# Decay sums of a gated delta-rule layer: from TensorE products to broadcast DMA, and the convolution's carry from PSUM

## Chip, cores and metric

One Trainium2 chip, eight NeuronCores. Each core runs the same program on its own half of one of four sequences; the metric is the device time of the slowest core in microseconds. No core talks to another. All times of one instruction below are from the profiled execution of the kernel before, on its slowest core (core 5).

## What is computed

The input is `x` of shape (4, 1024, 256). A gated delta-rule attention layer with 16 key heads and 32 value heads (two value heads per key head) is followed by a residual and a layer norm, then by a mixture of eight experts (top 2 of 8) with a residual and a layer norm. Cut to what the change touches:

```python
mixed = x @ W_qkv                                    # then a causal depthwise conv of 4 taps, then silu
q, k, v = split(silu(conv4(mixed)))
beta = sigmoid(x @ W_b)
g = -exp(A_log) * softplus(x @ W_a + dt_bias)        # one decay per token and value head
def step(S, (q, k, v, g, beta)):                     # per head, over the tokens
    S = S * exp(g)
    delta = (v - k @ S) * beta
    S = S + outer(k, delta)
    return S, q @ S
x = layernorm(x + project(gated(o, silu(x @ W_z))))
x = layernorm(x + moe(x))
```

The kernel works in chunks of 128 tokens. Inside a chunk it needs, for each value head, the 128 x 128 matrix exp(sum of g between token j and token i) * beta_j for j <= i, and zero elsewhere. Before the exponential these sums are the "decay sums" of the title.

## The kernel before, in words

Core c handles 1024 rows: 512 that lie ahead of its own half (kind PRE; zeros for the first half of a sequence) and its own 512 (kind OWN). Three phases follow one another: `build_prepare` (transposes of x, the projections for beta and g, constants; to about 35 us), `build_attention` (to about 980 us), `build_moe`.

In attention a **block** g is one key head and one kind, so there are 32 blocks; each has 4 chunks and 2 value heads, 8 units of 128 x 128. The work of a block is cut into named parts, and every engine runs its parts in an order written out by hand: the lists `FIRST` (the first blocks), `ORDER` (one regular round, repeated for rounds 3 to 14; a round is one key head, two blocks, about 55.8 us) and `LAST`. `run_pipeline` walks the list of an engine and calls the part's function; all engines are in order, and every hand-over is a semaphore. A name such as `B_q3/0:1` is part B_q3 of the even (0) block, one round behind (1). There is no scheduler: what the lists say is what each queue gets.

The parts that matter here:

- `A_p0..3` (key, query, two value projections): six 512-column matmuls into one of three banks (`project`), ScalarE's copy with the newest tap (`newest_tap`), VectorE's three other taps (`convolve`, L1390). The query is not needed in PRE blocks, where only its last 4 columns are projected. A PRE block leaves the last three columns of each projection for its OWN block: ScalarE copies them to `tail` (L1182), and VectorE's taps in the OWN block come in pairs, 509 to 511 columns from the bank and 1 to 3 from `tail`.
- `A_s*` tanh and gating, `A_t*` transposes to tokens, `A_n*` norms, `A_b*` transposes back.
- `S_0`, `S_1` and `D_0`, `D_1`: the decay sums. GpSimd spreads g of 4 units over 512 columns in two parts (`spread_decays`, L1614), TensorE multiplies them by a triangle and adds -30000 above the diagonal (`decay_sums`, L960 and L962: three 512-column matmuls in the one "front" bank), ScalarE takes four exponentials with log beta as bias (`decays`, L1249), once for each half of the block. VectorE multiplies the result with the key products (`key_matrix`, L1425, part `B_kk`) and, in OWN blocks, the query products (`B_qk`). There is one `decay` tile.
- `B_q0..5`, `B_x0..5`: six doubling steps of a triangular inverse (L1001, L1013, L1019 on TensorE; `mask_level`, L1452, on VectorE for four of them; L1271 and L1276 on ScalarE).
- `L_*` (PRE) and `F_*` (OWN): the recurrence over chunks: `ks` (L1034, then `value_residual`, L1473, on VectorE), `w0`, `bw` (`residual`, L1488), `cw` (`correct`, L1497), `sw` (`update_state`, L1515). `O_*`: outputs (`outputs`, L1527) and output projection. These share two PSUM banks in turn: a product may start only when the reader of the product two places before it in TensorE's list is done (`c_reader`).
- SP's queue loads the weights of coming heads, waiting for the split of the ones before (`load_weights`, L857) and the output weights (`load_w_o`, L861).

In the first rounds TensorE has filler transposes (`CLOCK_FILL`, L1137) at fixed places in its list.

## Time and profile before

| | |
|---|---|
| runs of the kernel before | 1143.03, 1141.75, 1142.85 us; median 1142.85 |
| profiled execution | span 1141.1 us from first to last instruction, its own device time not shown apart; the three runs lie 0.7 to 1.9 us above this span |
| cores | 1134.1 to 1141.1 us, granted TensorE clock 0.987 to 0.993 |
| PE busy | 1100.0 us, 96% |
| DVE (VectorE) busy | 882.5 us, 77% |
| ACT (ScalarE) busy | 878.5 us, 77% |
| POOL (GpSimd) busy | 629.8 us, 55% |
| DMA | 33.10 MB, 29 GB/s in the mean; the SP queue's packets take 9.0% of 16 engines |

A timeline row gives the start (us), the duration from the first instruction's start to the last one's end, engine, line of the program, operation, output<-input, and how many instructions are merged; in brackets the engine's idle time ahead of it and what ended it. A matmul's end is modelled: rows of TensorE overlap, and its real pace is read from start to start. The windows view gives for a stretch each engine's busy time and, in parentheses, its instructions.

### The profile page before, as it was taken

To read this page: it belongs to the slowest core of one execution; us is meant where nothing else is said; L and a number is where in the kernel's file an instruction comes from. 1 tells how busy PE (TensorE), PEld (TensorE's weight loads), DVE (VectorE), ACT (ScalarE), POOL (GpSimd) and SP (SyncE) were. 2 spreads that over 40 slices of the span, in tenths; PEclk is the share of its full clock that TensorE was granted. 3 is DMA by queue.
4 is the path that set the end of the run, shared out by engine and by line. 5 is a ranking of instruction groups with operands and counts; after the bars stand their busy time and mean duration, and the time that the engine had idled before them with its cause. 6 is when DMAs were issued, how large, how long until landed. Compare 5 with 4: busy or idle time off the path is not lost. (4 is left out here: it accounts for less than half of the span.)

```text
span 1141.1 us, 30124 instructions; the slowest of 8 cores (1134.1 to 1141.1 us)
## 1 busy us (share of the span) xinstructions
PE 1100.0 (96%) x10633; PEld 977.6 (86%) x10633; DVE 882.5 (77%) x1957; ACT 878.5 (77%) x2369; POOL 629.8 (55%) x695
## 2 busy tenths in 40 slices
PE   8799999999999999999999999999999998799997
PEld 8677888989898989898988889898988887688887
DVE  2778889898989898989888988888888864444445
ACT  3399898989898989898989898998988863244441
POOL 3245456565655555555656565656555542278762
PEclk8899999999999999999999999999999999999999
DMA  2100000000000000000000000001000020133200
GB/s 73 47 6 20 16 6 18 27 20 21 20 20 20 25 16 25 16 24 16 25 16 26 15 25 16 25 15 30 11 11 12 10 76 1 50 117 125 98 1 19
DMA packets 38561, 33.10 MB, mean 29 GB/s; under 512 B 5264, under 2 KB 34192, under 8 KB 38416
## 3 DMA queue, kind: packets, MB, share of 16 engines
q1 hardware_dynamic: 37440, 31.08, 9.0%
q8 instruction: 89, 1.46, 0.5%
q14 instruction: 56, 0.46, 0.1%
q10 hardware_dynamic: 976, 0.10, 0.1%
HBM read 30.65 MB, written 0.52 MB: 27 GB/s over the span
## 5 line engine op out<-in xcount | busy, mean ns | idle before, releaser
L1390 DVE SCALAR_TENSOR_TENSOR at_conv<-bank,conv_w,at_conv 128x511 f32<-128x511 f32 x336 | 250.0, 744 | 5.0 <-ACT at_tail L1182 1.6
L660 PE MATMUL bank<-x_s,w_s 128*128 128x512 f32 (+1 forms) x768 | 197.0, 390 | 0.9 <-PEq L328 0.9
L660 PEld LDWEIGHTS bank<-x_s,w_s 128*128 128x128 f32 x768 | 131.9, 190 | 22.0 <-issue 1.1
L1614 POOL TENSOR_SCALAR_AFFINE_SELECT at_spread<-tab_g 128x1024 fp32r<-128x1024 f32 x64 | 76.1, 1188 | 61.3 <-PE bank L962 47.5
L1452 DVE TENSOR_TENSOR at_x_l<-bank,level_mask 128x512 f16<-128x512 f32 x128 | 88.0, 687 | 26.0 <-PE bank L1001 25.1
L1045 PE MATMUL bank<-at_resid_r,at_inv_t 128*128 128x128 f32 x512 | 104.7, 290 | 3.2 <-ACT at_resid_r L1301 1.6
L1271 ACT ACTIVATE at_inv<-bank 128x512 f16<-128x512 f32 x160 | 97.5, 610 | 11.7 <-PE bank L1019 9.6
L1629 POOL TENSOR_SCALAR_AFFINE_SELECT at_b_t<-at_b_t 128x1024 f32<-128x1024 f32 x32 | 40.0, 1251 | 117.3 <-DVE at_b_t L1425 117.3
L1653 POOL TENSOR_TENSOR at_k_dec<-at_k_tok,at_last_decay 128x256 f32<-128x256 f32 x112 | 68.4, 613 | 65.4 <-PE bank L1045 65.2
L1276 ACT ACTIVATE at_inv_h<-bank 128x512 f16<-128x512 f32 x160 | 97.6, 610 | 0.0
L1178 ACT ACTIVATE at_conv<-bank,conv_w 128x512 f32<-128x512 f32 x112 | 79.1, 706 | 19.8 <-PE bank L660 14.1
L1045 PEld LDWEIGHTS bank<-at_resid_r,at_inv_t 128*128 128x128 f32 x512 | 81.2, 190 | 13.1 <-DVE at_resid_r L1488 4.6
L1045 PE MATMUL bank<-at_w_val,at_b_t 128*128 128x128 f32 x512 | 81.4, 286 | 2.4 <-DVE at_o_tok L1527 1.5
L1001 PEld LDWEIGHTS bank<-at_inv,at_b_h 128*128 128x128 f16 x1536 | 62.5, 98 | 23.9 <-issue 9.9
L1401 DVE SCALAR_TENSOR_TENSOR at_silu<-at_silu,at_conv 128x512 f32<-128x512 f32 x112 | 79.9, 724 | 2.5 <-ACT at_silu L1191 2.4
L1013 PE MATMUL bank<-at_inv_h,at_x_l 128*128 128x64 f16 x1536 | 77.7, 193 | 3.0 <-DVE at_x_l L1452 2.6
L1497 DVE TENSOR_TENSOR at_w_val<-at_w_val,bank 128x256 f32<-128x256 f32 x128 | 53.5, 418 | 34.4 <-PE bank L1045 32.0
L1001 PE MATMUL bank<-at_inv,at_b_h 128*128 128x64 f16 x1536 | 77.4, 193 | 2.0 <-ACT at_inv L1262 1.2
L1637 POOL TENSOR_TENSOR at_inv_h<-at_b_t,pair_mask 128x1024 f16<-128x1024 f32 x32 | 77.5, 2423 | 2.5
L1788 PE MATMUL bank<-moe_xT,moe_w_s 128*128 128x512 f32 x336 | 77.7, 390 | 0.1
L1249 ACT ACTIVATE at_decay<-bank,tab_b 128x128 f32<-128x128 f32 x256 | 75.1, 409 | 2.6 <-PE bank L962 2.3
L1045 PE MATMUL bank<-at_w_val,at_k_dec 128*128 128x128 f32 x448 | 74.7, 289 | 2.4 <-DVE at_w_val L1497 0.8
(200 smaller groups left out, 3100.3 us busy)
## 6 DMA issues: line engine op xcount, KB each, us to landing
w_raw<-in_w_proj SPq DMA_DIRECT2D x60, 128.0 KB, 2.5
moe_w_raw<-in_w SPq DMA_DIRECT2D x14, 512.0 KB, 5.3
at_w_o<-in_w_out SPq DMA_DIRECT2D x16, 256.0 KB, 3.3
w_raw<-in_w_proj SPq DMA_DIRECT2D x15, 256.0 KB, 3.1
moe_wo_raw<-in_wo SPq DMA_DIRECT2D x7, 512.0 KB, 6.4
w_raw_first<-in_w SPq DMA_DIRECT2D x2, 512.0 KB, 5.9
w_raw<-in_w_proj SPq DMA_DIRECT2D x1, 768.0 KB, 10.4
pre_x_pre<-in_x SPq DMA_DIRECT2D x1, 512.0 KB, 4.4
```

The costliest lines, as they stand in the source:

```text
L660: last = nc.tensor.matmul(out, w_s[:, a, kt, j * P:(j + 1) * P], x_s[:, b, kt, cols], start=(n == 0), stop=(n == KT * 3 - 1))
L1001: last = mm(bank_b[0][:, u * P // 2:(u + 1) * P // 2], b_h[:, g % 2, u, :], even_blocks(inv[:, g % 2, u, :], s), start=True, stop=True)
L1013: last = mm(bank_b[1][:, u * P // 2:(u + 1) * P // 2], x_l[l][:, u, :], odd_blocks(inv_h[:, g % 2, u, :], s), start=True, stop=True)
L1045: last = mm(c_bank(name, on)[:, h * P:(h + 1) * P], lhs_of(on, h), rhs[:, on.kind, h, :], start=True, stop=True)
L1178: last = copy(conv[:, j % 2], bank[:], ACT.Copy, scale=conv_w[:, g // KINDS, tap:tap + 1])
L1271: copy(even_blocks(inv[:, g % 2], s), bank_b[0][:].rearrange(shaped, u=UNITS, s=s), ACT.Copy).then_inc(inv_ready[l].sem, 1)
L1276: copy(odd_blocks(new, s), bank_b[1][:].rearrange(shaped, u=UNITS, s=s), ACT.Copy).then_inc(inv_t_ready[l].sem, 1)
L1390: tap = nc.vector.scalar_tensor_tensor(rows, ahead, weight, rows, ALU.mult, ALU.add)
L1401: nc.vector.scalar_tensor_tensor(silu[:, j % 2], silu[:, j % 2], 1.0, conv[:, j % 2], ALU.add, ALU.mult).then_inc(silu_done[j], 1)
L1452: nc.vector.tensor_tensor(even_blocks(x_l[l][:], s), bank_b[0][:].rearrange("p (u k s) -> p u k s", u=UNITS, s=s), mask.to_broadcast([P, U ...
L1637: nc.gpsimd.tensor_tensor(inv_h[:, g % 2], b_t[:, g % SLOTS], consts["pair_mask"][:].unsqueeze(1).to_broadcast([P, UNITS, P]), ALU.mult).t ...
L1788: last = mm(psum[2 * (m % 2) + w][:], w_of(e, a, w, kt)[:, m * P:(m + 1) * P], xT[:, x, kt, :], start=(n == 0), stop=(n == 3 * KT - 1))
```

## The change

1. The cumulated g of every chunk, which the preparation computes already for other tables, is copied (`g_sums`), turned so that a row holds 128 tokens, and stored to DRAM once (`g_store`, 128 KB). SP loads for each block a 4 KB row (8 units of 128 sums), repeated on all 128 partitions (512 KB), into one of three `decay` slots. GpSimd puts -1e9 above the diagonal in place (`S_0`; `S_1` is gone), ScalarE takes the same eight exponentials, now from SBUF and in place, with log beta minus the row's own sum as bias. `D_0` and `D_1` are gone from TensorE's lists.
2. `tail` is gone, and ScalarE's copies with it. VectorE forms, in a PRE block, the three columns that the taps of the OWN block would take from it (`carry`), straight from the bank: three more small instructions per projection. The OWN block adds them with its first, 3-column instruction; its other taps are three. The query's PRE projection is read by VectorE alone, `A_p1/0:0`.
3. The lists lose the removed parts, `A_p1` of PRE blocks moves from ScalarE's to VectorE's lists; nothing else in them moves. The fillers stay.

```diff
-FRONT_BANK_USES = ["D_0", "D_1", "B_kk", "B_qk", "B_t2"]
+FRONT_BANK_USES = ["B_kk", "B_qk", "B_t2"]
...
-            wait(act, decay_sum[p], g + 1)
-            wait(act, kk_scaled, g)
-            wait(act, m_ready, g // KINDS)
-            wait(act, last_ready, g)
+            wait(act, decay_masked, g + 1)
...
-                        last = copy(decay[:, u, :], front[:, i * P:(i + 1) * P], ACT.Exp,
-                                    bias=tab_b[:, g // KINDS, c, u % REP:u % REP + 1])
+                        rows = decay[:, g % DECAY_SLOTS, u, :]
+                        last = copy(rows, rows, ACT.Exp, bias=tab_b[:, g // KINDS, c, u % REP:u % REP + 1])
...
+            def load_decay(g):
+                wait(sp, kk_scaled, g - DECAY_SLOTS + 1)
+                wait(sp, m_ready, (g - DECAY_SLOTS + 1) // KINDS)
+                wait(sp, last_ready, g - DECAY_SLOTS + 1)
+                head, kind = g // KINDS, g % KINDS
+                rows = g_store[kind, head].rearrange("c h i -> (c h i)")
+                sp.dma_start(flat(decay[:, g % DECAY_SLOTS]), rows.unsqueeze(0).to_broadcast([P, UNITS * P])
+                             ).then_inc(decay_loaded[g % DECAY_SLOTS], 16)
...
+            sp.wait_ge(g_stored, 16)
+            load_decay(0)
             load_weights(1, range(PROJ))
+            load_decay(1)
...
             for head in range(2, HK):
+                if head + 1 < HK:
+                    load_decay(2 * head + 2)
+                    load_decay(2 * head + 3)
                 if head + 2 < HK:
                     load_weights(head + 2, range(PROJ))
                 load_weights(head, [ZP])
                 load_w_o(head)
...
-            def decay_sums(p):
-                    mm(out, consts["ident_h"][:], below[:], start=True, stop=False)
-                    for i in range(2):
-                        last = mm(out, after_r[:], spread[:, i], start=False, stop=(i == 1))
...
+            def mask_decays(g):
+                wait(pool, decay_loaded[g % DECAY_SLOTS], (g // DECAY_SLOTS + 1) * 16)
+                sums = decay[:, g % DECAY_SLOTS]
+                nc.gpsimd.affine_select(out=sums, in_=sums, compare_op=ALU.is_ge, fill=before_first, base=0,
+                                        pattern=[[0, UNITS], [1, P]], channel_multiplier=-1).then_inc(decay_masked, 1)
...
+                    def carry_step(k):
+                        rows = carry[:, j, 0:TAIL - k]
+                        if k == 0:
+                            return nc.vector.tensor_scalar(rows, last, weight(0), None, ALU.mult)
+                        wait(dve, tap_done, carried[j])
+                        return nc.vector.scalar_tensor_tensor(rows, last[:, k:], weight(k), rows, ALU.mult, ALU.add)
...
+                    if g % KINDS == OWN:
+                        nc.vector.scalar_tensor_tensor(out[:, 0:TAIL], bank[:, 0:TAIL], weight(TAIL), carry[:, j, :],
+                                                       ALU.mult, ALU.add).then_inc(tap_done, 1)
```

In the regular round the change moves these rows. **VectorE, end of the last value projection's taps of an OWN block (`A_p3/1:1`), then the outputs of a chunk (`O_qm1/1:1`) and the residual (`F_ks0/0:0`).** Before:

```order
L1390 SCALAR_TENSOR_TENSOR at_conv<-bank,conv_w,at_conv 128x511
L1390 SCALAR_TENSOR_TENSOR at_conv<-at_tail,conv_w,at_conv 128x1
L1390 SCALAR_TENSOR_TENSOR at_conv<-bank,conv_w,at_conv 128x510
L1390 SCALAR_TENSOR_TENSOR at_conv<-at_tail,conv_w,at_conv 128x2
L1390 SCALAR_TENSOR_TENSOR at_conv<-bank,conv_w,at_conv 128x509
L1390 SCALAR_TENSOR_TENSOR at_conv<-at_tail,conv_w,at_conv 128x3
L1527 SCALAR_TENSOR_TENSOR at_o_tok<-bank,tab_c,at_o_tok 128x128 x2
L1473 SCALAR_TENSOR_TENSOR at_resid<-bank,tab_c,at_v_tok 128x128 x2
```

In the changed kernel:

```order
L1410 SCALAR_TENSOR_TENSOR at_conv<-bank,conv_w,at_carry 128x3
L1422 SCALAR_TENSOR_TENSOR at_conv<-bank,conv_w,at_conv 128x511
L1422 SCALAR_TENSOR_TENSOR at_conv<-bank,conv_w,at_conv 128x510
L1422 SCALAR_TENSOR_TENSOR at_conv<-bank,conv_w,at_conv 128x509
L1390 TENSOR_SCALAR at_carry<-bank,conv_w 128x3
L1392 SCALAR_TENSOR_TENSOR at_carry<-bank,conv_w,at_carry 128x2
L1392 SCALAR_TENSOR_TENSOR at_carry<-bank,conv_w,at_carry 128x1
L1565 SCALAR_TENSOR_TENSOR at_o_tok<-bank,tab_c,at_o_tok 128x128 x2
L1511 SCALAR_TENSOR_TENSOR at_resid<-bank,tab_c,at_v_tok 128x128 x2
```

The three instructions of the query's carry now stand between the taps and the outputs.

**VectorE, norm of the keys, then the taps of a value projection of a PRE block, then outputs (`A_n0/0:0`, `A_p3/0:0`, `O_qm0/0:0`).** Before:

```order
L1414 TENSOR_TENSOR at_k_tok<-bank,at_rnorm 128x512
L1390 SCALAR_TENSOR_TENSOR at_conv<-bank,conv_w,at_conv 128x511
L1390 SCALAR_TENSOR_TENSOR at_conv<-bank,conv_w,at_conv 128x510
L1390 SCALAR_TENSOR_TENSOR at_conv<-bank,conv_w,at_conv 128x509
L1527 SCALAR_TENSOR_TENSOR at_o_tok<-bank,tab_c,at_o_tok 128x128 x2
```

In the changed kernel:

```order
L1452 TENSOR_TENSOR at_k_tok<-bank,at_rnorm 128x512
L1422 SCALAR_TENSOR_TENSOR at_conv<-bank,conv_w,at_conv 128x511
L1390 TENSOR_SCALAR at_carry<-bank,conv_w 128x3
L1422 SCALAR_TENSOR_TENSOR at_conv<-bank,conv_w,at_conv 128x510
L1392 SCALAR_TENSOR_TENSOR at_carry<-bank,conv_w,at_carry 128x2
L1392 SCALAR_TENSOR_TENSOR at_carry<-bank,conv_w,at_carry 128x1
L1422 SCALAR_TENSOR_TENSOR at_conv<-bank,conv_w,at_conv 128x509
L1565 SCALAR_TENSOR_TENSOR at_o_tok<-bank,tab_c,at_o_tok 128x128 x2
```

Three small instructions came in; the last tap is behind two that depend on one another.

**TensorE in the same stretch of the round.** Before:

```order
L1045 MATMUL bank<-at_resid_r,at_inv_t 128x128 x2
L960 MATMUL bank<-at_below,ident_h 128x512
L962 MATMUL bank<-at_spread,at_after_r 128x512 x2
L1082 MATMUL bank<-ident,at_o_tok 128x128 x4
L1001 MATMUL bank<-at_inv,at_b_h 128x64 x8
L1045 MATMUL bank<-at_w_val,at_k_dec 128x128 x2
L660 MATMUL bank<-x_s,w_s 128x512 x6
```

In the changed kernel:

```order
L1061 MATMUL bank<-at_resid_r,at_inv_t 128x128 x2
L1098 MATMUL bank<-ident,at_o_tok 128x128 x4
L1017 MATMUL bank<-at_inv,at_b_h 128x64 x8
L1061 MATMUL bank<-at_w_val,at_k_dec 128x128 x2
L675 MATMUL bank<-x_s,w_s 128x512 x6
```

The three matmuls of `D_0` are gone; those of `D_1`, a little later, likewise.

## Rows read from the trace of the kernel before

**Rows 1.** Windows view, two regular rounds: window, length, busy times, clock, DMA share, GB/s.

```profile
448.00:559.80 111.80, 111.04 (x1183) 99.91 (x1181) 98.19 (x221) 100.92 (x285) 66.21 (x76) 1.00 0.07 21
```

**Rows 2.** Timeline of TensorE in one round.

```profile
504.53 0.39 PE L960 MATMUL bank<-at_below,ident_h 128*128 128x512 f16 x1
...
505.22 0.41 PE L1001 MATMUL bank<-at_inv,at_b_h 128*128 128x64 f16 x8
...
525.89 0.39 PE L960 MATMUL bank<-at_below,ident_h 128*128 128x512 f16 x1
...
529.38 0.39 PE L960 MATMUL bank<-at_below,ident_h 128*128 128x512 f16 x1
...
552.01 0.38 PE L960 MATMUL bank<-at_below,ident_h 128*128 128x512 f16 x1
```

**Rows 3.** Timeline of VectorE: from a wait for TensorE to the outputs.

```profile
524.40 0.69 DVE L1452 TENSOR_TENSOR at_x_l<-bank,level_mask 128x512 f16<-128x512 f32 x1 [0.49 <-PE bank L1001]
...
532.59 0.60 DVE L1527 SCALAR_TENSOR_TENSOR at_o_tok<-bank,tab_c,at_o_tok 128x128 f32<-128x128 f32 x2
```

**Rows 4.** Timeline of TensorE behind those outputs.

```profile
532.83 0.40 PE L1001 MATMUL bank<-at_inv,at_b_h 128*128 128x64 f16 x8
533.34 0.67 PE L1034 MATMUL bank<-at_state,at_kT 128*128 128x256 f32 x2
```

**Rows 5.** Timeline of VectorE: taps of a PRE key projection and the residual behind them.

```profile
516.99 2.31 DVE L1390 SCALAR_TENSOR_TENSOR at_conv<-bank,conv_w,at_conv 128x511 f32<-128x511 f32 x3
519.22 0.60 DVE L1473 SCALAR_TENSOR_TENSOR at_resid<-bank,tab_c,at_v_tok 128x128 f32<-128x128 f32 x2
```

**Rows 6.** Timeline of TensorE behind that residual.

```profile
519.96 0.68 PE L1045 MATMUL bank<-at_w_val,at_k_dec 128*128 128x128 f32 x4
```

**Rows 7.** Timeline of VectorE: OWN taps with pairs, then outputs; the wait ahead of them.

```profile
505.51 0.74 DVE L1390 SCALAR_TENSOR_TENSOR at_conv<-bank,conv_w,at_conv 128x511 f32<-128x511 f32 x1
...
507.87 0.60 DVE L1515 SCALAR_TENSOR_TENSOR at_state<-at_state,tab_c,bank 128x128 f32<-128x128 f32 x2
...
510.62 0.21 DVE L1390 SCALAR_TENSOR_TENSOR at_conv<-at_tail,conv_w,at_conv 128x3 f32<-128x3 f32 x1
510.91 0.61 DVE L1527 SCALAR_TENSOR_TENSOR at_o_tok<-bank,tab_c,at_o_tok 128x128 f32<-128x128 f32 x2
...
558.50 0.69 DVE L1452 TENSOR_TENSOR at_x_l<-bank,level_mask 128x512 f16<-128x512 f32 x1 [0.52 <-PE bank L1001]
```

**Rows 8.** Timeline of TensorE behind the outputs of rows 7.

```profile
511.68 0.42 PE L1045 MATMUL bank<-at_resid_r,at_inv_t 128*128 128x128 f32 x2
```

**Rows 9.** Timeline of VectorE in the preparation: two instructions, the second waiting for the first.

```profile
30.65 0.18 DVE L614 TENSOR_SCALAR pre_a_log<-pre_a_log 128x32 f32<-128x32 f32 x1
30.87 0.42 DVE L615 TENSOR_TENSOR pre_g_all<-pre_g_all,pre_a_log 128x256 f32<-128x256 f32 x1
```

**Rows 10.** Timelines of VectorE and TensorE around the fourth decay product.

```profile
552.21 0.69 DVE L1452 TENSOR_TENSOR at_x_l<-bank,level_mask 128x512 f16<-128x512 f32 x1
...
553.30 0.42 PE L1013 MATMUL bank<-at_inv_h,at_x_l 128*128 128x64 f16 x8
```

**Rows 11.** Timelines of ScalarE and TensorE at the start of attention.

```profile
37.91 1.14 ACT L1249 ACTIVATE at_decay<-bank,tab_b 128x128 f32<-128x128 f32 x4 [1.18 <-PE bank L962]
...
43.46 0.60 PE L934 MATMUL bank<-ident,at_silu 128*128 128x128 f32 x4
```

**Rows 12.** DMA view: target, queue, count, KB each, median us to landing.

```profile
pre_x_pre<-in_x SPq DMA_DIRECT2D x1, 512.0 KB, 4.4
acc<-in_x SPq DMA_DIRECT2D x1, 512.0 KB, 7.6
```

**Rows 13.** Timelines of SP's queue and of GpSimd in the round.

```profile
548.35 0.37 SPq L861 DMA_DIRECT2D at_w_o<-in_w_out x1
...
519.06 1.09 POOL L1614 TENSOR_SCALAR_AFFINE_SELECT at_spread<-tab_g 128x1024 fp32r<-128x1024 f32 x1
```

376 lines of the change are left out of this document (193 added, 183 removed).

## The prediction, as made before the changed kernel ran

> **What bounds the kernel now.** I read the windows view first: in two regular rounds TensorE is busy for 111.0 of 111.8 us, VectorE for 98.2, ScalarE for 100.9 [rows 1]. That looks like a kernel set by TensorE alone, with 5.5 us of idle time a round on ScalarE and 6.8 on VectorE. The reader should distrust the first figure: rows of TensorE overlap, so a short wait disappears under the modelled end of the matmul before it. So I then read the timelines of one round side by side, for places where TensorE starts something exactly when another engine has released it.
>
> There are three such places, and all three wait for VectorE.
>
> (a) At 532.83 TensorE starts eight 64-column products, and at 533.34 the next one [rows 4]. The same kind of group takes 0.24 us from start to start elsewhere, so it stood for some 0.27 us. The product at 533.34 (`L_ks0/1:0`) takes the PSUM bank that the outputs two places ahead still hold, and VectorE ends those at 532.59 + 0.60 = 533.19 [rows 3]; 0.15 us later TensorE goes on. VectorE had last waited for TensorE at 524.40 [rows 3], and between the two it has no gap longer than about 0.15 us. So from 524.40 to 533.34 the time is VectorE's.
>
> (b) The residual behind the key's taps ends at 519.22 + 0.60 = 519.82 [rows 5], and the product that takes its bank starts at 519.96 [rows 6], 0.14 us later.
>
> (c) The outputs of `O_qm1/1:1` end at 510.91 + 0.61 = 511.52 [rows 7], and `L_w00/0:0`, which takes their bank, starts at 511.68 [rows 8]. VectorE last waited for TensorE at 558.50, which one round (55.8 us) earlier is 502.7 [rows 7].
>
> **The change part by part.**
>
> TensorE loses 64 groups of three matmuls. At 504.53 the group takes 505.22 - 504.53 = 0.69 us from start to start [rows 2]; 64 x 0.69 = 44.2 us, four groups or 2.76 us a round. What is it worth? The groups at 525.89 and 529.38 [rows 2] lie inside (a): TensorE would come to its bank 1.38 us sooner and wait 1.38 us longer. Worth nothing. The one at 504.53 lies inside (c). Worth nothing. The one at 552.01 [rows 2] has TensorE ahead of a product that also needs VectorE's masked blocks, ready at 552.21 + 0.69 = 552.90 [rows 10]; with 0.15 us for the hand-over it could start at 553.05 in place of 553.30 [rows 10]: worth 0.25 us, at least 0 and at most 0.69.
>
> VectorE gains work at exactly these places. The steps are priced from rows. Three bare taps take 519.22 - 516.99 = 2.23 us [rows 5]; three taps with their three small partners 507.87 - 505.51 = 2.36 us [rows 7]. So a small instruction that stands between two taps is hidden but for the last, 0.13 us. A small one that must wait for the one ahead of it costs 30.87 - 30.65 = 0.22 us [rows 9].
> - PRE projection (three a round): two small instructions stand between taps, but the third waits for the second: + 0.22 us each.
> - OWN projection: one small instruction and a wait for it, then three bare taps: 0.22 + 2.23 = 2.45 against 2.36, + 0.09 each.
> - Query's carry: three small ones in a chain, 0.22 + 0.22 + 0.13 = 0.57 us. VectorE there started the outputs 0.29 us behind its last small tap (510.62 to 510.91 [rows 7]) where 0.13 would do, since ScalarE was late; ScalarE loses its copy of the tail there and I let VectorE use the 0.16: + 0.41 us.
>
> On the path, a round: in (c) two OWN projections and the query's carry, 0.18 + 0.41 = 0.59; in (b) one PRE projection, 0.22; in (a) two, 0.44; the gain at 552.01, -0.25. Sum: **+ 1.00 us a round**. Twelve rounds are regular and one on each side runs nearly the same order: 14 x 1.00 = + 14.0 us.
>
> The other 8 of the 64 groups stand in the first rounds, two of them beside fillers: six x 0.69 = 4.1 us, worth 0 to 4.1; I take 2.
>
> The start has a new chain: sums stored to DRAM, loaded back, masked, and only then the four exponentials, which stand ahead of the first tanh in ScalarE's list. In the trace they start at 37.91 [rows 11]. The new transfer of 512 KB can start when attention does, at 35 us, and behind the store: 35 + 2.2 for the store (an estimate between nothing and the 4.4 of the larger transfer) + 4.4 for a load of 512 KB [rows 12] + 1.1 for the mask [rows 13] = 42.7, which is 4.8 later. Fillers keep TensorE occupied until its first transposes at 43.46 [rows 11] and cover a part. I take + 2; bounds 0 and + 8 (loads of 7.6 [rows 12]).
>
> Costed at nothing: **GpSimd** loses one of two selects of 1.09 us a block [rows 13], and it ends no wait at these places; without its idle time the 35 us would count for us, not against. **ScalarE** loses five small copies a round and the waits for the front bank. **The loads**: SP issues a head's output weights at 548.35 [rows 13] and the next two blocks' sums right behind; GpSimd asks for the first of them one round after 519.06, at 574.9 [rows 13]. That is 26 us for a transfer of at most 7.6 [rows 12]. The weight loads behind them in SP's queue wait in any case for splits of the next round. 16.8 MB more in 1.1 ms is little beside the 33 MB of now.
>
> ScalarE's exponentials now read SBUF where they read PSUM; no row has the same operation from SBUF. It has 5.5 us of idle time a round [rows 1], and I cost it at nothing, at most 0.5 us a round. On this the Trainium skill speaks against the change (VectorE: DVE Perf Modes, section on the TRN2 errata): ScalarE pays 224 fixed cycles from SBUF and 172 from PSUM. As an estimate from that page, 52 cycles x 256 exponentials at 1.2 GHz would be 11 us of ScalarE's time; if none of it were covered the sum would be 11 higher. This stands apart from my sum.
>
> **Sum**: + 14.0 - 2 + 2 = + 14. The profiled execution spans 1141.1 us, so 1155.1 by its own time; the median of the runs lies 1.75 above that span, and 1142.85 + 14 = about **1157**.
>
> **Rivals.**
>
> *TensorE's own time sets every stage.* For it: 111.0 of 111.8 us busy [rows 1]. Then all groups count: -44.2 + 2 = 1100.7. It decides if the hand-overs at 511.68, 519.96 and 533.34 are coincidences, that is, if VectorE could have ended earlier, for example because its list's stalls go with TensorE's. Against it: the stand of 0.27 us ahead of 533.34. A half of it (two of four groups worth their price, VectorE's steps half as dear) would be 14 x (-1.38 + 0.6) = -11, about 1132. Together 0.22. The Trainium skill (Perfetto Trace Analysis, Identifying the Most-Contended Engine) says to work first on the engine with the highest occupancy, which would be this case; the same section warns that matmul busy time is a poor measure of it, which agrees with the stand that rows 3 and 4 show.
>
> *The small steps are nearly hidden.* If VectorE's dependent steps cost 0.13 us and not 0.22, and the group at 552.01 is worth its 0.69: (c) 0 + 0.39 - 0.16 = 0.23, (b) 0.04, (a) 0.09, less 0.69 gives -0.33 a round, -4.6, with the rest 1138; with the gain at 0.25, + 1.5. So 1138 to 1145. Chance 0.13.
>
> *The sums come late.* If SP's queue held them back, GpSimd would stand at its mask, then ScalarE, then VectorE at the key matrix. It decides above 26 us from issue to landing; each us above costs one a round, 10 us above would give 1157 + 14 x 10 = 1297. Nothing in the profile speaks for it, and a late first block is in the sum. Chance 0.05.
>
> **How the numbers follow.** Forecast 0.60, TensorE's time 0.22, hidden steps 0.13, late sums 0.05. The forecast's own range: low, + 0.4 a round and a free start, 14 x 0.4 - 2 = + 4, 1147; high, no gain at 552.01 (1.25) and 0.5 for ScalarE, 14 x 1.75 + 5 = + 29, 1172. The range has to hold 8 in 10: it keeps the 1172 and reaches down over the hidden steps to the half case of the first rival, 1128; the full gain to 1101 and late sums are left out. About 0.2% (2.3 us) is what a measurement of this kernel tells from no change. Faster: 0.22 and most of the lower half of the hidden steps, 0.28. Same: 0.10. Slower: 0.62.
>
> **What the changed profile would show.** The round grows from 55.8 to 56.8 us. TensorE's busy time falls by some 45 us to about 1055 while the span grows; ahead of the products that follow `O_qm0/0:0` and `O_qm1/1:1` it now stands for more than 1 us, released by VectorE's outputs. VectorE's busy time rises by about 20 us or more. Two carry rows lie ahead of the last tap of PRE projections. SP's queue moves 50 MB; the loads land within 8 us and GpSimd's mask never waits for them but in the first block. I am wrong if the round gets shorter than 55.8 us, if TensorE's waits there are released by ScalarE or GpSimd, or if GpSimd's mask waits for a load in the regular rounds.

## The result, and the profile after

The changed kernel took 1186.75 us (median of five, 1174.42 to 1219.51) against 1142.85 before; the ratio is 1.031 (1.021 to 1.041). It is slower, as forecast, but by 44 us and not by 14, and the time lies above the range.

The views below are of the profiled execution of the changed kernel. The cores first.

```profile
core 0: 1168.9 us, clock 0.983
...
core 3: 1158.1 us, clock 0.993
core 4: 1185.0 us, clock 0.963
core 5: 1183.4 us, clock 0.961
core 6: 1163.4 us, clock 0.990
```

Then the windows view of core 4 and of core 3 at the end of the kernel: busy time of PE, PEld, DVE, ACT and POOL with instruction counts, granted clock, DMA share, GB/s.

```profile
1030.00:1180.00 150.00, 149.65 (x763) 133.25 (x762) 62.16 (x129) 53.13 (x76) 87.73 (x49) 0.81 0.17 56
```

```profile
1030.00:1155.00 125.00, 122.25 (x719) 108.53 (x717) 57.14 (x106) 48.66 (x70) 85.26 (x47) 1.00 0.20 66
```

Cores 4 and 5 got 0.81 of the clock for the last 155 us where core 3 got all of it. It cost core 4 about 16 us (from the last issue of output weights, 959.92, to the end 225.1 us, against 209.3 in the same core before). The kernel before loses clock on a pair or a whole die of cores in some of its own executions too (1155.24 us with two cores at a mean clock of 0.967, where 1142.46 was its lowest on that chip), so I don't count this part as the change's, and below the lowest time stands beside a median that such executions raise; whether the change makes them more frequent isn't shown. The lower clock doesn't explain the miss by itself: in the execution of 1174.42 us no core was below 0.984 in the mean, and it is 32 us above before and 2 above the range. The other six cores of the profiled execution took 1158.1 to 1168.9 us where before took 1134.1 to 1141.1. What the change itself costs in the mean of the cores is 27 us, which I read core by core from SP's issues of output weights, one a round:

```profile
213.06 0.39 SPq L874 DMA_DIRECT2D at_w_o<-in_w_out  x1
270.88 0.39 SPq L874 DMA_DIRECT2D at_w_o<-in_w_out  x1
...
950.33 0.38 SPq L874 DMA_DIRECT2D at_w_o<-in_w_out  x1
```

| mean of the cores, us | before | after | more |
|---|---|---|---|
| start to the first of these issues | 211.1 | 218.5 | 7.4 |
| one of the next 11 rounds | 55.79 | 57.56 | 1.77, times 11 = 19.5 |
| from the last issue to the end, core 3 | 207.8 | 207.8 | 0 |

The round behind these 11 is 0.86 us longer than before and the last, shorter one 0.66 us shorter, so these two add 0.2. The cores also lie further apart at the first issue, 213.1 to 224.2 us against 208.6 to 213.4: the slowest core, which sets the time, pays 11 us at the start and not 7.4.

The rounds before are 55.7 to 56.1 long. After they come in two lengths, 57.3 to 57.5 and 57.7 to 57.9. In this part **round** means this mean of 11.

The page, busy time by engine:

```profile
PE 1101.0 (93%) x10445; PEld 970.1 (82%) x10445; DVE 902.0 (76%) x2017; ACT 882.1 (74%) x2306; POOL 594.7 (50%) x661
```

PE did not fall to 1055: on core 4 the lower clock at the end stretches it. On core 3, at full clock there, it fell by 20 us (1076.5 against 1096.4 before) where 44 us of work are gone; the modelled ends, which stretch into a wait, hide the rest. What TensorE waits for, from 225 to 820 us, is plainer (total us, times, longest):

```profile
PE bank L1050 <- DVE at_o_tok L1565: 8.5, 10, 0.9
PE bank L1017 <- ACT at_inv L1273: 5.3, 10, 0.5
PE bank L1061 <- DVE at_o_tok L1565: 5.0, 11, 0.5
PE bank L1061 <- DVE at_resid L1511: 2.6, 10, 0.3
PE bank L965 <- DVE at_silu L1439: 2.4, 7, 0.4
```

The first, third and fourth lines are the forecast's places (a), (c) and (b), once a round each. VectorE at (c), its timeline (start, duration):

```profile
525.90 2.32 DVE L1422 SCALAR_TENSOR_TENSOR at_conv<-bank,conv_w,at_conv 128x511 f32<-128x511 f32 x3
528.13 0.21 DVE L1390 TENSOR_SCALAR at_carry<-bank,conv_w 128x3 f32<-128x3 f32 x1
528.38 0.47 DVE L1392 SCALAR_TENSOR_TENSOR at_carry<-bank,conv_w,at_carry 128x2 f32<-128x2 f32 x2
528.77 0.60 DVE L1565 SCALAR_TENSOR_TENSOR at_o_tok<-bank,tab_c,at_o_tok 128x128 f32<-128x128 f32 x2
```

TensorE behind these outputs, which stood at [rows 8] without a wait that the view showed:

```profile
529.52 0.41 PE L1061 MATMUL bank<-at_resid_r,at_inv_t 128*128 128x128 f32 x2 [0.45 <-DVE at_o_tok L1565]
```

The query's carry takes 528.77 - 528.13 = 0.64 us. At (b), VectorE:

```profile
534.82 0.74 DVE L1422 SCALAR_TENSOR_TENSOR at_conv<-bank,conv_w,at_conv 128x511 f32<-128x511 f32 x1
...
535.61 0.74 DVE L1422 SCALAR_TENSOR_TENSOR at_conv<-bank,conv_w,at_conv 128x510 f32<-128x510 f32 x1
536.26 0.53 DVE L1392 SCALAR_TENSOR_TENSOR at_carry<-bank,conv_w,at_carry 128x2 f32<-128x2 f32 x2
536.71 0.74 DVE L1422 SCALAR_TENSOR_TENSOR at_conv<-bank,conv_w,at_conv 128x509 f32<-128x509 f32 x1
537.37 0.60 DVE L1511 SCALAR_TENSOR_TENSOR at_resid<-bank,tab_c,at_v_tok 128x128 f32<-128x128 f32 x2
```

A PRE projection now takes 537.37 - 534.82 = 2.55 us where [rows 5] had 2.23: + 0.32, of which the two dependent steps (536.26 to 536.71) are most. With the two projections ahead of (a), the outputs there end at 551.40 + 0.60, and TensorE goes on at 552.15, after a wait of 0.85. Laid over the round before, product for product, TensorE's starts ahead of (c) are 17.14 us apart (510.55 and 527.69), behind it 17.84 (511.68 at [rows 8] and 529.52), behind (b) 18.16 (519.96 at [rows 6] and 538.12), behind (a) 18.81 (533.34 at [rows 4] and 552.15). So (c) adds 0.70 us, (b) 0.32 and (a) 0.65: 1.67 together.

The second length of the rounds comes from a place that the prediction doesn't name. A short round's gating product of VectorE, then a long one's with GpSimd and TensorE around it:

```profile
571.68 0.68 DVE L1439 SCALAR_TENSOR_TENSOR at_silu<-at_silu,at_conv 128x512 f32<-128x512 f32 x1
```

```profile
628.94 0.61 POOL L1682 TENSOR_TENSOR at_k_dec<-at_k_tok,at_last_decay 128x256 f32<-128x256 f32 x1
...
629.03 1.07 DVE L1439 SCALAR_TENSOR_TENSOR at_silu<-at_silu,at_conv 128x512 f32<-128x512 f32 x1
...
630.15 0.66 PE L965 MATMUL bank<-ident,at_silu 128*128 128x128 f32 x4 [0.33 <-DVE at_silu L1439]
```

When GpSimd has started first, by 0.09 us here, VectorE's product takes 1.07 us in place of 0.68, and TensorE waits. This parts the rounds without exception: of the 88 rounds (11 on each of 8 cores) 43 hold a gating product of more than 0.9 us and take 57.71 to 57.86, the other 45 hold none and take 57.32 to 57.48. Before, GpSimd had the second select there (`S_1`), which waited for TensorE and began behind the product.

### The profile page after: what moved, and what is told of

It is laid out like the page before. It is cut to its first block and busy times, and to the rows that moved or that the text cites. A ratio compares the mean times of both kernels' runs of the same rounds, so it can differ in the third digit from the quotient of the medians.

```text
span 1185.0 us, 29684 instructions; the slowest of 8 cores (1158.1 to 1185.0 us)
## 1 busy us (share of the span) xinstructions
PE 1101.0 (93%) x10445; PEld 970.1 (82%) x10445; DVE 902.0 (76%) x2017; ACT 882.1 (74%) x2306; POOL 594.7 (50%) x661
## 5 line engine op out<-in xcount | busy, mean ns | idle before, releaser
L1252 ACT ACTIVATE at_decay<-at_decay,tab_b 128x128 f32<-128x128 f32 x256 | 84.0, 437 | 7.4 <-POOL at_decay L1647 7.1
L1816 PE MATMUL bank<-moe_xT,moe_w_s 128*128 128x512 f32 x336 | 89.4, 433 | 0.0
L1439 DVE SCALAR_TENSOR_TENSOR at_silu<-at_silu,at_conv 128x512 f32<-128x512 f32 x112 | 82.6, 747 | 7.3 <-ACT at_silu L1197 7.3
L1816 PEld LDWEIGHTS bank<-moe_xT,moe_w_s 128*128 128x128 f32 x336 | 72.9, 219 | 14.3
L1050 PE MATMUL bank<-at_state,at_kT 128*128 128x256 f32 x224 | 73.5, 410 | 11.3 <-DVE at_o_tok L1565 10.2
```

The source lines that it names most:

```text
L1252: last = copy(rows, rows, ACT.Exp, bias=tab_b[:, g // KINDS, c, u % REP:u % REP + 1])
L1439: nc.vector.scalar_tensor_tensor(silu[:, j % 2], silu[:, j % 2], 1.0, conv[:, j % 2], ALU.add, ALU.mult).then_inc(silu_done[j], 1)
L1816: last = mm(psum[2 * (m % 2) + w][:], w_of(e, a, w, kt)[:, m * P:(m + 1) * P], xT[:, x, kt, :], start=(n == 0), stop=(n == 3 * KT - 1))
```

## The experiments

The theory at the start: VectorE's small steps at the three hand-overs make the round longer, TensorE's 2.76 us are worth nothing there. Its rivals: the products or their removal matter after all; or the other half of the change (loads, exponentials from SBUF, GpSimd's lost select) costs. Ratios are to the kernel before on the same chip. The round is the finest measure: between the cores of a kernel it differs by 0.02 to 0.33 us, and the clock is 1.00 from 225 to 820 us also where it is low in the last part.

### The two halves apart

**decay_only** is the changed kernel with the convolution as before (`tail`, ScalarE's copies, six VectorE instructions per OWN projection). **carry_only** is the kernel before with VectorE's carry.

> The decay sums come by DMA as in the change, but the convolution's tail scheme of before is kept (ScalarE copies the tail, VectorE's taps in pairs). Theory (the added time of the rounds is VectorE's carry steps, and TensorE's freed time is worth nothing): the regular round is back at 55.5 to 55.8 us; the whole lies 1.5 to 11 us over the kernel before, from the late first blocks alone, 1144 to 1154. Rival 1 (the loads or ScalarE's exponentials from SBUF lengthen the round): the round stays at 57 us or more, 1160 to 1185. Rival 2 (TensorE's freed time counts once VectorE is not loaded with the carry): the round falls to 53.0 to 54.4 us, 1105 to 1125.

> The kernel before with the carry alone: VectorE forms the carry, decay sums stay TensorE's products. Theory: the regular round is 57.3 to 57.5 us (55.76 + 0.72 + 0.30 + 0.65), the start as before, so 1142.85 + 12 x 1.65 = about 1162. Rival (the change's loss comes from the loads or the exponentials): the round is 55.8 to 56.2 us and the whole 1143 to 1148.

| | median, us | ratio | round |
|---|---|---|---|
| decay_only | 1155.2 | 1.012 (1.000 to 1.023) | 56.54 |
| carry_only | 1171.85 (lowest 1163.36) | 1.025 (1.013 to 1.037) | 57.47 |

The carry alone costs 1.68 us a round, nearly the whole's 1.77, as the theory had it. The decay half was to cost nothing (a round of 55.5 to 55.8) and costs 0.75: a miss. VectorE's timeline in decay_only, with GpSimd at work beside it (its 0.61 us product at 499.51):

```profile
499.68 0.98 DVE L1413 SCALAR_TENSOR_TENSOR at_silu<-at_silu,at_conv 128x512 f32<-128x512 f32 x1
...
509.03 0.52 DVE L1402 SCALAR_TENSOR_TENSOR at_conv<-at_tail,conv_w,at_conv 128x1 f32<-128x1 f32 x1
...
510.13 0.20 DVE L1402 SCALAR_TENSOR_TENSOR at_conv<-at_tail,conv_w,at_conv 128x2 f32<-128x2 f32 x1
510.26 0.73 DVE L1402 SCALAR_TENSOR_TENSOR at_conv<-bank,conv_w,at_conv 128x509 f32<-128x509 f32 x1
510.92 0.63 DVE L1402 SCALAR_TENSOR_TENSOR at_conv<-at_tail,conv_w,at_conv 128x3 f32<-128x3 f32 x1
```

Instructions with both inputs in SBUF take 0.3 to 0.4 us more when GpSimd has begun before them (0.11 us before the first and the last of these steps); taps from the bank don't. Over all cores of decay_only, from 225 to 820 us, 167 `tail` steps began with at least 0.25 us of a GpSimd instruction of more than 0.4 us still to come and took 0.52 to 0.63 us, the other 840 at most 0.26; 329 taps from the bank began so and took at most 0.75, as the others. The halves add to 2.43 and the whole costs 1.77; the whole has no `tail` steps that could be held, which may be a part of the difference.

### TensorE's products put back, read by nobody

**ghost**: the changed kernel with the 64 product groups back in their places in TensorE's list, into the front bank, with operands that are at hand.

```diff
+                    mm(front[:], consts["ident_h"][:], below[:].rearrange("p u i -> p (u i)"), start=True, stop=False)
+                    for i in range(2):
+                        mm(front[:], x_s[:, 0, 0, 0:P], x_s[:, 0, i, 0:COLS], start=False, stop=(i == 1))
```

> The changed kernel with 64 groups of three 512-column products put back on TensorE at the places of the removed ones, into the front bank, read by nobody. Theory (TensorE's freed time lies wholly in waits for VectorE): the regular round stays at 57.3 to 57.7 us. Rival (a part of the freed time was a gain that hides a larger loss elsewhere): the round grows by up to 2.76 us, 60 us. Further: if the lower granted clock of a pair of cores in the last 160 us comes with TensorE's idle time in the rounds, it is gone here and the slowest core is about 1168; if not, one pair again lies some 17 us behind the others in about half of the executions.

Median 1171.14 (1169.34 to 1172.65), ratio 1.022 (1.013 to 1.030), round 57.55 to 57.69 by core against 57.56. Adding 2.76 us of TensorE's work a round costs at most 0.13, so in the changed kernel, with VectorE's longer steps, its absence is worth no more than that. What it was worth without these steps, the last experiments ask.

### One step moved, a piece at a time

**step_behind**: the third carry step stands behind the last tap, so a tap lies between it and the second; TensorE's next use of the bank waits for it. **query_later**: in the regular round the query's carry stands behind `B_kk/1:1`, so that (c) comes sooner.

```diff
-                        if back == TAIL and g % KINDS == PRE:
-                            carry_step(back - 1).then_inc(tap_done, 1)
+                            if g % KINDS == PRE:
+                                carry_step(back - 1).then_inc(pre_carried[j], 1)
```

```diff
-        L_sw1/1:1 A_p3/1:1 A_p1/0:0 O_qm1/1:1 F_ks0/0:0 B_kk/1:1 A_s2/1:1 L_bw0/0:0 L_cw0/0:0 F_bw0/0:0 L_sw0/0:0
+        L_sw1/1:1 A_p3/1:1 O_qm1/1:1 F_ks0/0:0 B_kk/1:1 A_p1/0:0 A_s2/1:1 L_bw0/0:0 L_cw0/0:0 F_bw0/0:0 L_sw0/0:0
```

> The changed kernel with the third carry step of PRE projections placed behind the last tap instead of ahead of it, so that each small step stands beside a tap. Theory (VectorE's steps between the last wait for TensorE and the hand-over are paid at full price): the three-tap group falls from 2.55 to 2.36 us, the round from 57.4 by 3 x 0.19 = 0.57 to 56.8 to 56.9 us. Rival (the hand-overs wait for something else): the round stays at 57.3 to 57.7 us.

> The changed kernel with the query's three carry steps behind the key matrix in the regular rounds, not ahead of the outputs. Theory (these steps are paid at (c) at 0.64 us less the 0.16 for which VectorE waited for ScalarE): the wait ahead of L_w00 falls by about 0.5, the round from 57.3 to 57.7 down to 56.8 to 57.2 us, if no collision with GpSimd comes in their place. Rival (VectorE pays for them wherever they stand): the round is unchanged.

step_behind: lowest 1162.54, ratio 1.016 (1.004 to 1.028), rounds of two lengths, 56.79 and 57.17 in the mean. That is 0.58 off each, as expected: three dependent steps at 0.19 us. But 60 of the 88 rounds are now long ones, where 43 were, so the mean round, 57.05, is only 0.51 shorter and above the expected 56.9. query_later: median 1179.7, ratio 1.028 (1.026 to 1.031), rounds 57.5 and 57.9, in the mean 57.73: a miss. The wait at (c) is gone from TensorE's list of waits, but another took its place, since the carry now stands ahead of the gating product:

```profile
PE bank L965 <- DVE at_silu L1439: 11.8, 21, 0.8
```

### The first rounds: late sums, and the clock

**load_early**: the fourth block's sums are loaded ahead of the weights of head 2 (`+ load_decay(3)` in front of the loop). **after_fill**: the changed kernel with idle products as in ghost, but in the first rounds' list alone.

> The changed kernel with the fourth block's sums asked for ahead of the third head's weights in SP's queue, not behind them. Theory (a part of the slow start is this load: GpSimd stands 5.7 to 6.5 us for it): GpSimd's wait of some 6 us at 86 to 94 us is gone, the first regular rounds begin 2 to 5 us sooner (issue of the output weights at 213 to 217 in place of 213 to 224 us), the rounds stay at 57.3 to 57.8 us, the whole is about 1165 where all cores keep their clock. Rival (the start is slow by the first block's chain and by the granted clock alone): the issue stays at 218 us in the mean.

> The changed kernel with the idle products in the first rounds alone. Theory: GpSimd's select of the seventh block's key matrix, at 211.5 us in the mean over the cores of the changed kernel, comes at 208 to 209 us, rounds of 57.3 to 57.8 as before. If the clock that a pair of cores loses in the last 160 us comes from the start, it is kept here; I expect that it does not, and that one pair again loses it in some executions.

load_early's lowest is 1177.14, where before took 1146.45 on that chip, with its start as long as the changed kernel's (first issue at 219.6 us in the mean, 218.5 there). What GpSimd waits for, changed kernel and then load_early, up to 225 us:

```profile
POOL at_decay L1647 <- DMA at_decay<-g_store: 26.0, 2, 19.5
```

```profile
POOL at_decay L1648 <- DMA at_decay<-g_store: 17.8, 1, 17.8
```

The second wait, 6.5 us, went away and nothing came sooner: that block's sums were late but not on the path. The expected gain of 2 to 5 us is a miss. after_fill: 1170.65 (1167.54 to 1171.96), ratio 1.021 (1.011 to 1.031); the seventh key select of GpSimd, which ends the first rounds, comes at 209.5 us in the mean of cores (208 to 209 were expected) where the changed kernel has 211.5 and before 204.0. The windows of core 1 show why, changed kernel first and ghost, which has the same idle products there, second:

```profile
110.00:115.00 5.00, 2.72 (x55) 2.15 (x52) 3.74 (x8) 4.98 (x12) 0.00 (x0) 0.90 0.02 3
115.00:120.00 5.00, 5.00 (x46) 4.88 (x44) 3.16 (x5) 3.39 (x14) 1.35 (x3) 0.50 0.01 2
```

```profile
110.00:115.00 5.00, 4.14 (x61) 2.91 (x59) 3.74 (x8) 4.25 (x11) 0.69 (x1) 1.00 0.02 5
115.00:120.00 5.00, 3.79 (x58) 3.32 (x58) 4.23 (x8) 4.74 (x18) 0.61 (x2) 1.00 0.00 0
```

Without the products TensorE is busy for 2.72 of 5 us from 110 to 115, and in the next 5 us it is at 0.50 of its clock, its lower level of 1.2 GHz; with them it stays at 2.4 GHz. after_fill agrees: its clock is 1.00 in both windows, and in the mean from 60 to 225 us 1.00 on every core, where the changed kernel has 0.97 to 0.99. So 2 of the 7.5 us by which this select is late (211.5 against 204.0) come with the products' removal from the first rounds, and the granted clock is what its windows show changed. Of the rest, carry_only's start shows 2.7 (206.7 against 204.0) and block 0's late exponentials 1.9 (its key select at 51.1 against 49.3).

### GpSimd's select put back, read by nobody

If the decay half costs by GpSimd's changed timing, an idle select at `S_1`'s places should undo it: **decay_pool** is decay_only with one, reading a table and writing a spare tile; **decay_pool_early** adds load_early's edit.

> decay_only with one idle select of GpSimd put back at each place where the second select of before stood (it writes a spare tile and waits for nothing). Theory (the 0.75 us a round of decay_only are VectorE instructions that read only SBUF and are stretched by GpSimd work that now starts 1.5 us sooner): the silu product falls from 0.98 back to 0.68 us, the tail steps from 0.52 and 0.63 to 0.21 us, the round from 56.55 to 55.8 to 56.0 us, the whole to about 1147. Rival 1 (ScalarE's exponentials from SBUF, 4 x 0.1 us a round, are on the path): the round stays at 56.3 us or more. Rival 2 (GpSimd's extra work delays its other work): 56.6 us or more.

> decay_pool and load_early together: decay sums by DMA, the tail scheme of before, GpSimd's idle select, the fourth block's load early. Theory: round 55.8 to 56.0 us, start 1 to 4 us behind before, whole 1144 to 1147, so no gain over before: TensorE's freed 44 us lie in waits for VectorE. Rival (with all the side costs gone some of TensorE's time counts): below 1140.

Both missed: 1172.72 and 1172.46, ratios 1.022 (1.020 to 1.024) and 1.023 (1.019 to 1.027), rounds 57.2 to 57.5, longer than decay_only's 56.54 and not shorter. GpSimd's and VectorE's timelines in decay_pool:

```profile
506.95 1.10 POOL L1620 TENSOR_SCALAR_AFFINE_SELECT at_spare<-tab_b 128x1024 f16<-128x1024 f32 x1
507.17 1.42 DVE L1414 SCALAR_TENSOR_TENSOR at_silu<-at_silu,at_conv 128x512 f32<-128x512 f32 x1
```

and in the kernel before, the same place:

```profile
495.03 0.68 DVE L1401 SCALAR_TENSOR_TENSOR at_silu<-at_silu,at_conv 128x512 f32<-128x512 f32 x1
```

```profile
495.14 1.52 POOL L1614 TENSOR_SCALAR_AFFINE_SELECT at_spread<-tab_g 128x1024 fp32r<-128x1024 f32 x1 [0.24 <-PE bank L962]
```

By these rows not the select but its wait for TensorE's last product had mattered: it put GpSimd 0.11 us behind VectorE, and GpSimd bore the delay (1.52 in place of 1.09 at [rows 13]). Without the wait GpSimd is 0.22 us ahead, and VectorE bears it. The next experiments put this to the test.

### GpSimd kept behind VectorE

**decay_tuned**: decay_only, where in the regular rounds GpSimd's key product waits for VectorE's gating product, and two other parts move out of the OWN taps. **carry_tuned**: the changed kernel with that wait, step_behind's order, and the query's carry between `L_bw0/0:0` and `L_cw0/0:0`. **decay_tuned_fill**: decay_tuned with after_fill's idle products.

```diff
+            def keys_behind_silu(on):
+                if on.c % 4 == 0 and on.head + 2 in REGULAR:
+                    wait(pool, silu_done[QUERY], on.head + 2)
+                decay_keys(on)
```

> decay_only with GpSimd's work moved away from VectorE's instructions that read only SBUF: the key scaling F_key0 waits for the end of the query's silu product, and in GpSimd's regular round L_key0 and the weight split W_2 stand behind B_x4 and B_round. Theory (an SBUF-only instruction of VectorE that starts inside one of GpSimd's is held until that one ends; 0.31 + 0.31 + 0.42 us a round): the silu product is back at 0.68 us, the tail steps at 0.21, the round falls from 56.55 to 55.5 to 55.9 us, cores on an undisturbed clock some 8 us below decay_only's (1142 to 1147). Rival (ScalarE's longer exponentials are what holds the round): the stretched instructions are short again and the round stays above 56.3.

> The changed kernel with all that the experiments blame taken off the hand-overs, the carry still formed by VectorE: third carry step behind the last tap, the query's carry between the residual L_bw0 and the correction L_cw0, where VectorE waits 0.59 us for TensorE, and F_key0 of GpSimd behind the silu product. Theory: 57.56 - 0.57 - 0.50 to 0.64 - 0.15 = 56.2 to 56.35 us a round. Rival (the query's steps cost the same wherever they stand, as when they stood behind the key matrix): 56.8 us or more.

> decay_tuned with idle products of the removed groups' shape put back on TensorE in the first rounds alone. Theory (without them TensorE idles more between 90 and 130 us and its granted clock falls to the lower level for 5 to 15 us): the clock stays at 1.00 there, the key matrices of blocks 2 and 3 are 22.1 us apart and not 23.3 to 24.4, the seventh block's comes 2 us sooner than in decay_tuned; the round is decay_tuned's; 1140 to 1145 in all. Rival: the clock falls all the same, or the products cost what they give.

| | lowest and median, us | ratio | round |
|---|---|---|---|
| decay_tuned | 1145.3, 1155.41 | 1.002 (0.995 to 1.010) | 55.84 |
| carry_tuned | 1150.26, 1163.66 | 1.008 (1.001 to 1.016) | 56.12 |
| decay_tuned_fill | 1145.74, 1146.65 | 1.003 (0.997 to 1.008) | 55.86 |

decay_tuned's round fell by 0.70: nearly all of decay_only's 0.75 was GpSimd's start beside VectorE. None of its `tail` steps and gating products from 225 to 820 us is held any more on any core, and none of carry_tuned's 88 rounds holds a gating product of more than 0.9 us. The exponentials from SBUF, GpSimd's masks and 17 MB more of loads, less what the removed products give, come to 0.05 us a round. carry_tuned's round is 0.08 below the range expected, decay_tuned_fill's lowest 0.7 above its own; its first issue comes at 213.0 us in the mean against decay_tuned's 214.2. And yet no version is faster than before, whose lowest on that chip is 1140.3, though TensorE has 44 us less to do.

### What the 44 us were hiding

The prediction says that VectorE holds the round. If it does so alone, lighter taps must let the saving out. **before_less** and **decay_less** are before and decay_tuned without the middle one of VectorE's three taps and its `tail` partner. **before_both_less** and **decay_both_less** leave that tap out too, and take one exponential of 512 columns for four of 128, with one bias for all. **decay_act_less** is decay_tuned with the merged exponentials alone.

```diff
+                        if back == 2:
+                            continue
```

```diff
-                        last = copy(rows, rows, ACT.Exp, bias=tab_b[:, g // KINDS, c, u % REP:u % REP + 1])
+                    rows = decay[:, g % DECAY_SLOTS, p * HALF:(p + 1) * HALF, :].rearrange("p u i -> p (u i)")
+                    last = copy(rows, rows, ACT.Exp, bias=consts["eps4"][:, 0:1], scale=1e-3)
```

> The kernel before without the convolution's middle tap (leaves out one 510-column instruction of VectorE and its tail partner in each projection, 5 us of VectorE's time a round). Theory (before the change TensorE's own time stands close behind VectorE's hand-overs): the round falls from 55.79 only by the stand of TensorE at the hand-overs, to 55.1 to 55.5 us. Rival (TensorE has much room before the change as well): 54.5 us or less.

> decay_tuned without the same middle tap. Theory (TensorE's 2.76 us a round are real, and hidden only behind VectorE): with VectorE relieved the round falls from 55.83 to 52.5 to 54.0 us, 1.3 us or more below before_less. Rival (TensorE's removed products were covered by something else too, ScalarE's exponentials or the recurrence from chunk to chunk): within 0.5 us of before_less.

> before_less with the same merged exponentials (bias of the first unit for all four), TensorE's products still there. Theory (TensorE's own time is next, right behind): 55.0 to 55.5 us a round, at least 0.7 above decay_both_less. Rival (TensorE has room before the change too): level with decay_both_less.

> decay_less with ScalarE relieved too: each half block's four exponentials are one of 512 columns with a fixed small bias and scale 0.001 (leaves out the middle tap, log beta, the row's own sum and the size of the decays), some 0.65 us of ScalarE's time four times a round. Theory (VectorE and ScalarE stand level ahead of TensorE; relieving one alone shows the other): the round falls from 55.64 to 53.0 to 54.6 us. Rival (a chain from chunk to chunk through all engines sets the round): 55.3 us or more.

> decay_tuned with the merged exponentials alone, all taps kept. Theory (VectorE alone holds the three hand-overs as well as ScalarE did): 55.2 to 55.8 us a round. Rival (ScalarE, not VectorE, is the one that held decay_tuned's round): 54.5 us or less.

| taps, exponentials | with products: ratio, round | without products: ratio, round |
|---|---|---|
| all | before: 1, 55.79 | decay_tuned: 1.002, 55.84 |
| fewer taps | before_less: 0.993 (0.991 to 0.994), 55.67 | decay_less: 0.997 (0.995 to 0.998), 55.64 |
| fewer taps, merged exponentials | before_both_less: 0.992 (0.990 to 0.993), 55.67 | decay_both_less: 0.989 (0.984 to 0.993), 55.06 |
| merged exponentials | | decay_act_less: 1.003 (1.001 to 1.005), 55.93 |

Each row's two rounds differ by what the products are worth, less what the exponentials from SBUF and the loads cost: nothing, nothing, 0.61 us. In the kernel before, both lighter forms stop at 55.67 of 55.79, whatever VectorE and ScalarE are spared. That is TensorE's own time: on no core of either form does the view show TensorE waiting between 225 and 820 us. VectorE is only 0.12 above it. The windows of before_both_less, then decay_both_less:

```profile
272.00:828.00 556.00, 554.08 (x5896) 498.68 (x5893) 441.93 (x989) 489.35 (x1299) 333.43 (x380) 1.00 0.07 21
```

```profile
272.00:828.00 556.00, 544.27 (x5830) 486.80 (x5829) 445.68 (x1004) 492.06 (x1310) 307.53 (x362) 1.00 0.13 40
```

Decay_less, expected at 52.5 to 54.0, shows that ScalarE is as near: its round falls only when the exponentials are merged too. Its exponentials read SBUF, which takes ScalarE longer (below), and no run has fewer taps with single exponentials from PSUM and no products, so that part of this "nothing" is open; in the first row decay_act_less closes it, since merging there gives nothing. The other expectations missed as well: before_less and before_both_less lie above theirs (55.1 to 55.5 and 55.0 to 55.5), decay_both_less between its theory (53.0 to 54.6) and its rival (55.3 or more), decay_act_less 0.13 above its range. With both lighter, 2.76 us less of products still give 0.61 only. TensorE in before_both_less, and then in decay_both_less, from the same product on, with ScalarE's instruction that the latter waits for:

```profile
519.43 0.40 PE L1019 MATMUL bank<-at_x_l,at_inv_h 128*128 128x64 f16 x8
519.66 0.42 PE L1045 MATMUL bank<-at_resid_r,at_inv_t 128*128 128x128 f32 x2
519.92 0.39 PE L960 MATMUL bank<-at_below,ident_h 128*128 128x512 f16 x1
...
521.07 0.41 PE L1001 MATMUL bank<-at_inv,at_b_h 128*128 128x64 f16 x8
```

```profile
513.86 0.40 PE L1036 MATMUL bank<-at_x_l,at_inv_h 128*128 128x64 f16 x8
...
515.51 0.41 PE L1018 MATMUL bank<-at_inv,at_b_h 128*128 128x64 f16 x8 [0.53 <-ACT at_inv L1281]
```

```profile
514.84 0.61 ACT L1281 ACTIVATE at_inv<-bank 128x512 f16<-128x512 f32 x1
```

From the product that ends one doubling level to the one that begins the next takes 521.07 - 519.43 = 1.64 us with a decay product between them, and 515.51 - 513.86 = 1.65 us without. The 0.69 us product lay in the time that the level needs anyway to go through ScalarE and back. That wait is in the changed kernel too, 5.3 us in the list of waits above, once a round. This is one of the four products of a round. Laid over each other on core 3, the two kernels show what the others give: without the product that starts at 498.63 in before_both_less TensorE is 0.27 us ahead for good, without the one at 523.41 0.26, without the one at 545.98 0.07. With nothing at 519.92 that is the 0.61, to rounding. The one at 523.41 gives its full 0.69 at first and loses 0.43 of it 3 us later, again to ScalarE:

```profile
520.53 0.68 PE L1062 MATMUL bank<-at_w_val,at_b_t 128*128 128x128 f32 x4 [0.21 <-ACT at_w_val L1319]
```

## Why the prediction was right or wrong

The direction and the places were right. What failed are mainly three terms of the sum: VectorE's dependent steps were priced too low, GpSimd's changed timing was put at nothing, and the first rounds were taken for a gain of 2 us where they cost. Together they make 27 us out of the forecast's 14.

- **Where TensorE waits**: right at the three hand-overs, which are all waits for VectorE now; ghost shows that the products are worth 0.13 us a round at most in the changed kernel. The reason given was incomplete. VectorE's cover of 0.12 us is thin; behind it stand ScalarE and the doubling's way through it, and it took the last five kernels to see that. One wait for ScalarE (5.3 us) stands in the changed kernel's list too, at a place that the prediction doesn't name. Taking VectorE's load away would hardly have made the products' removal pay: with fewer taps it gives nothing, and with ScalarE lighter too 0.61 us a round. The Trainium skill (Perfetto Trace Analysis, Identifying the Most-Contended Engine) would start from the busiest engine; here that engine lost 44 us of work, and no form that computes the whole layer got faster.
- **The three steps a projection**, the term that was mis-sized: priced at 0.22 us for the exposed one after [rows 9], measured 0.32 for a PRE projection (2.55 against 2.23) and 0.64 less the 0.16 of room for the query's. (c) 0.70 against 0.59, (b) 0.32 against 0.22, (a) 0.65 against 0.44. An estimate from one pair of instructions in the preparation stood for a chain in another place. Step_behind shows the price from the other side: 0.58 off a round of either length for three.
- **The gain of 0.25 at 552.01**: came and didn't last. In the aligned rounds the product at 551.77 stands at 570.64 in the changed kernel, 18.87 us on; the one at 553.30 at 571.82, 18.52 on, so 0.35 nearer. Behind VectorE's gating product, which ends at 571.68 + 0.68, the distance is 18.79 again (554.70 and 573.49): 0.08 is left.
- **GpSimd costed at nothing**: wrong. "It ends no wait at these places" is true of what it hands over, but its removed work moved its other work in time. Held products cost 0.39 us in 43 of the changed kernel's 88 rounds (0.19 of the 1.77); in decay_only they and the held `tail` steps were 0.70 of the 0.75. Two inputs of VectorE in SBUF and a GpSimd instruction begun before it: every held row above is of that form. The Trainium skill (SBUF — State Buffer, Who interferes with whom) states the rule: a VectorE instruction with two SBUF inputs contends with a GpSimd instruction that reads SBUF, and the one that starts first holds the other up. The rows agree, 0.68 to 1.07 and 1.42 us behind it, 1.09 to 1.52 for GpSimd when it comes second. It should have stood among the rivals.
- **Sum of a round**: 1.00 forecast. The short rounds are 57.37 - 55.79 = 1.58 longer (1.67 when the three places are read apart), and the long ones add 0.39 in about half of the rounds, 0.19 in the mean. 14 rounds at 1.00 became 11 at 1.77 and two more that add 0.2; the part behind them costs nothing on a core with its full clock.
- **The first rounds' - 2**: wrong in sign. The removed products cost 2 us by the granted clock, and VectorE's steps 2.7, for which the sum had at most the one round of its fourteen that lies ahead of the regular ones. **The start chain's + 2**: 1.9 measured.
- **ScalarE's exponentials**: each takes 28 ns longer, and the 256 together 8.9 us more of busy time, 35 ns each, by the groups of the page, before and after (below). Next to nothing of it reached the end: decay_tuned's round is 0.05 longer than before, and decay_act_less, which makes eight instructions a block into two, is no shorter. The estimate from the Trainium skill (VectorE: DVE Perf Modes, section on the TRN2 errata) was 43 ns each, 11 us in all; the rows agree in sign and show four fifths of it in busy time.

```profile
L1249 ACT ACTIVATE at_decay<-bank,tab_b 128x128 f32<-128x128 f32 x256 | 75.1, 409 | 2.6 <-PE bank L962 2.3
```

```profile
L1252 ACT ACTIVATE at_decay<-at_decay,tab_b 128x128 f32<-128x128 f32 x256 | 84.0, 437 | 7.4 <-POOL at_decay L1647 7.1
```

- **The loads**: land in 6.2 us in the median, and no mask waits in a regular round. A mask waited once more than forecast, in the first rounds, off the path.

By these steps the change costs 27 us in the mean of the cores, just inside the forecast's upper end of 29 over before's 1142.85. The measured median lies above that end by the 16 us of the two cores' lower clock, for which the range had no room; the 1174.42 us of the execution without it lies 2 above too, since the slowest core starts its regular rounds 11 us late where the mean is 7.4.

What stays open: why the sum of the halves is 0.66 us more than the whole, beyond the `tail` steps; 0.9 of the 7.5 us that the first rounds lose by their last select, and why the cores lie further apart there; why GpSimd comes first in some rounds of the changed kernel and not in others; and whether the change has a part in how often cores lose their clock at the end.

## What to carry to other kernels

Before work is taken from the busiest engine, ask what the chain around it needs without it: a product between two levels of a chain through another engine can be free, as the 0.69 us one at 519.92 was, and three engines within 0.2 us of each other in a round, as here, leave next to nothing to win on one. A few columns moved onto an engine that ends waits cost their fixed price there, 0.32 us here for a step that the next tap had to stand behind and 0.13 for one beside a tap; put them behind the last tap. When work leaves GpSimd, look at which VectorE instructions with two SBUF inputs its remaining work now starts just ahead of, and give it a wait that keeps it behind.

## What the runs showed of the hardware

- VectorE's product of two SBUF tiles, 0.68 us alone, took 0.98 to 1.42 when a GpSimd instruction had begun 0.09 to 0.22 us before it; a 1- or 3-column step of 0.2 us took 0.52 and 0.63, begun 0.11 us behind one. Taps with one input in PSUM took 0.75 us at most either way. With VectorE ahead by 0.11 us it was GpSimd's select that grew, 1.09 to 1.52.
- TensorE's clock was 0.50 for 5 us at 115 us on core 1 without the products and 1.00 with them, at 2.72 and 4.14 us busy of the 5 before.
- A clock of 0.81 for the last 155 us cost core 4 16 us.
